# Attention normalisers for a whole tile in one PSUM bank, handed to the rows of each head through DRAM (linear attention and RWKV channel mix, 8 cores of a Trainium2)

## What was changed

- A table `ks32` holds the sum of keys once more, but 32 columns wide for each chunk; two of its columns are not zero, one for each head of the chunk. Chunk `c` writes to the 32 partitions from `32 * (c % 4)` of bank 7, chunks `c` and `c + 4` add up there, and so one bank holds the 16 normalisers of a tile. The eight products (`n_b`) stand together behind the first chunk of `k_b`.
- ScalarE does one logarithm and one exponential on the whole bank (`n_rows`).
- The queue of SyncE stores 16 rows of 512 float32 to DRAM in four DMAs and loads each of them back to 64 partitions, 16 DMAs for a tile (`rc_rows`). Four slots receive the eight chunks: two are those of before, two are those of `h2tok`.
- VectorE's `q_norm` of chunks 0 to 2 stands behind chunks 5 to 7 of `k_b`, the five others behind them all, ahead of `out_of`.
- Without the products of 128 columns in between, the chunks of `k_b` and `q_b` go round three banks in plain order. The first tile keeps the old way. Its constants are got by `norm_const`.

```diff
--- before.py
+++ after.py
...
@@ -55,6 +55,7 @@
     cols_h = nc.dram_tensor("cols", [128, 40], F32, kind="ExternalInput").ap()
     bo_h = nc.dram_tensor("bo", [D], F32, kind="ExternalInput").ap()
     rsd_h = nc.dram_tensor("rsd", [S], F32).ap()
+    rcd_h = nc.dram_tensor("rcd", [128, TT], F32).ap()
     xsv = x_h.rearrange("(n p) d -> p n d", p=128)
     xtv = xt_h.rearrange("(c p) t -> p c t", p=128)
     osv = out_h.rearrange("(n p) d -> p n d", p=128)
@@ -106,9 +107,9 @@
         boB = e(nc.sbuf_tensor("boB", [128, D], F32))
         rB = e(nc.sbuf_tensor("rB", [128, TT], F32))
         junk = e(nc.sbuf_tensor("junk", [128, 2, D], BF16))
-        idn = e(nc.sbuf_tensor("idn", [128, 128], BF16))
+        RIM = region("RIM", 512)
+        idn, maskbd = RIM[:, 0:128], RIM[:, 128:256]
         ones = e(nc.sbuf_tensor("ones", [128, 128], BF16))
-        maskbd = e(nc.sbuf_tensor("maskbd", [128, 128], BF16))
         cols = e(nc.sbuf_tensor("colsb", [128, 40], F32))
         bkc, bqf, bvc = cols[:, 0:8], cols[:, 8:16], cols[:, 16:24]
         murc, mukc = cols[:, 24:32], cols[:, 32:40]
...
@@ -175,6 +177,13 @@
         h2tok = RKB.rearrange("p (n d) -> p n d", n=2)
         rcp = f32(RKA).rearrange("p (n t) -> p n t", n=2)
 
+
+
+        ks32 = RIM.rearrange("p (c f) -> p c f", c=NCH)
+        rcN = f32(RRW)
+
+        rcp2 = f32(RKB).rearrange("p (n t) -> p n t", n=2)
+
         PS = e(nc.psum_tensor("PS", [128, 4096], F32))
 
         def bank(b):
@@ -184,6 +193,15 @@
             return PS[:, k * 1024:(k + 1) * 1024]
 
         kvP = PS[:, 3072:4096]
+
+        def rc_slot(c):
+            return (rcp if c % 4 < 2 else rcp2)[:, c % 2, :]
+
+        def q_bank(i, c):
+            return 4 + (16 * (i - 1) + c) % 3
+
+        def k_bank(i, c):
+            return 4 + (16 * i + 8 + c) % 3
 
         def xslot(n):
             return X[:, n % 8, :]
@@ -449,41 +467,51 @@
                         pe.wait_ge(sem["qr"], 7 + c)
                     else:
                         pe.wait_ge(sem["nl"], 7)
-                elif c == 1:
-                    pe.wait_ge(sem["kr"], 8 * (i - 1))
                 else:
-                    pe.wait_ge(sem["nl"], 8 * i - 1 + c // 2)
-                q_chunk(i, c, 4 + c % 3)
+                    pe.wait_ge(sem["kr"], 8 * (i - 2) + c + 6)
+                q_chunk(i, c, q_bank(i, c))
 
             def k_b(i, c):
                 if c == 0:
                     pe.wait_ge(sem["xk"], 8 * (i + 1))
                     if i == 0:
                         pe.wait_ge(sem["wfl"], 64)
-                if i + 1 < NT:
-                    if c < 2:
-                        pe.wait_ge(sem["qr"], 8 * (i + 1) + 6 + 2 * c)
-                    else:
-                        pe.wait_ge(sem["nl"], 8 * (i + 1) + c - 1)
-                elif c >= 3:
+                if c >= 3:
                     pe.wait_ge(sem["kr"], 8 * i + c - 2)
+                elif i + 1 < NT:
+                    pe.wait_ge(sem["qr"], 8 * (i + 1) + c + 6)
                 else:
-                    pe.wait_ge(sem["nl"], 8 * (i + 1))
                     pe.wait_ge(sem["kr"], 8 * i)
-                b = 4 + (2 * c + 2) % 3
                 for kd in range(NCH):
-                    ins = pe.matmul(bank(b), WF[:, kd, c * 128:(c + 1) * 128],
+                    ins = pe.matmul(bank(k_bank(i, c)),
+                                    WF[:, kd, c * 128:(c + 1) * 128],
                                     xk[:, kd, :],
                                     start=(kd == 0), stop=(kd == NCH - 1))
                 ins.then_inc(sem["pkf"], 1)
 
-            def n_b(i, c):
-
-                if c == 0:
-                    pe.wait_ge(sem["qr"], 8 * i + 7)
+            def norm_const():
+                pe.wait_ge(sem["nl"], 8)
+                pe.wait_ge(sem["ks32"], 4)
+                for c in range(NCH):
+                    g = 32 * (c % 4)
+                    ins = pe.matmul(bank(7)[g:g + 32, 0:1], ks32[:, c, :],
+                                    ones[:, 0:1], start=(c < 4),
+                                    stop=(c >= 4), skip_group_check=True)
+                ins.then_inc(sem["pcN"], 1)
+
+            def n_b(i):
+
+                pe.wait_ge(sem["qr"], 8 * (i + 1))
+                if i == 1:
+                    pe.wait_ge(sem["cN"], 1)
                 else:
-                    pe.wait_ge(sem["kr"], 8 * (i - 1) + c)
-                n_chunk(i, c, 4 + (2 * c + 3) % 3)
+                    pe.wait_ge(sem["nlc"], i - 1)
+                for c in range(NCH):
+                    g = 32 * (c % 4)
+                    ins = pe.matmul(bank(7)[g:g + 32, :], ks32[:, c, :],
+                                    qn[:, c, :], start=(c < 4),
+                                    stop=(c >= 4), skip_group_check=True)
+                ins.then_inc(sem["pnc"], 1)
 
             def r_b(i, s):
                 if s == 0:
@@ -503,6 +531,8 @@
             for i in range(NT):
                 for s in range(NSUB):
                     o_b(i, s)
+                    if i == 0 and s == 0:
+                        norm_const()
                 if i == 0:
                     for c in range(NCH):
                         q_b(1, c)
@@ -516,8 +546,8 @@
                         v_b(i - 1, s)
                 for c in range(NCH):
                     k_b(i, c)
-                    if i + 1 < NT:
-                        n_b(i + 1, c)
+                    if c == 0 and i + 1 < NT:
+                        n_b(i + 1)
                 for s in range(NSUB):
                     r_b(i, s)
             for s in range(NSUB):
@@ -676,10 +706,15 @@
                             OP.mult, OP.add).then_inc(sem["cB"], 1)
 
             def q_norm(i, c):
-                v.wait_ge(sem["rcp"], 8 * i + c + 1)
-                v.wait_ge(sem["pn"], 8 * i + c + 1)
+                if i == 0:
+                    v.wait_ge(sem["rcp"], c + 1)
+                    v.wait_ge(sem["pn"], c + 1)
+                else:
+                    v.wait_ge(sem["rcl%d" % (c % 4)],
+                              32 * (2 * (i - 1) + c // 4 + 1))
                 v.scalar_tensor_tensor(qn[:, c, :], qn[:, c, :], EPS,
-                                       rcp[:, c % 2, :], OP.add, OP.mult
+                                       rcp[:, c % 2, :] if i == 0
+                                       else rc_slot(c), OP.add, OP.mult
                                        ).then_inc(sem["qn"], 1)
 
             for c in range(NCH):
@@ -687,6 +722,18 @@
                 v.tensor_copy(WO[:, c, :], pair(c % 2)
                               ).then_inc(sem["Mev"], 1)
                 q_norm(0, c)
+
+            v.wait_ge(sem["fold"], 24)
+            v.wait_ge(sem["ksbd"], 1)
+            v.memset(ks32[:, :, :], 0.0).then_inc(sem["ksz"], 1)
+            v.wait_ge(sem["ksz"], 1)
+            for k in range(2):
+                for a in range(2):
+                    hs = slice(64 * a, 64 * a + 64)
+                    v.tensor_copy(ks32[hs, 4 * k:4 * k + 4,
+                                       2 * k + a:2 * k + a + 1],
+                                  kcol[hs, 4 * k:4 * k + 4].unsqueeze(2)
+                                  ).then_inc(sem["ks32"], 1)
 
 
             def y_out(i, s):
...
@@ -804,6 +851,10 @@
 
             for i in range(NT):
                 y_out(i, 0)
+                if i == 0:
+                    v.wait_ge(sem["pcN"], 1)
+                    v.tensor_scalar(cN[:, :], bank(7)[:, 0:1], EPS, EPS,
+                                    OP.mult, OP.add).then_inc(sem["cN"], 1)
                 y_out(i, 1)
                 x2_of(i, 0)
                 y_out(i, 2)
@@ -856,11 +907,12 @@
                     kr_of(i, c)
                     if c > 0:
                         ks_of(i, c - 1)
-                        if i + 1 < NT:
-                            q_norm(i + 1, c - 1)
+                        if i + 1 < NT and c >= 5:
+                            q_norm(i + 1, c - 5)
+                ks_of(i, 7)
                 if i + 1 < NT:
-                    q_norm(i + 1, 7)
-                ks_of(i, 7)
+                    for c in range(3, NCH):
+                        q_norm(i + 1, c)
                 if i > 0:
                     for s in range(NSUB):
                         out_of(i - 1, s)
@@ -970,6 +1022,20 @@
                 sc.activation(qn[:, c, :], bank(b), AF.Relu,
                               bias=bqF[:, c:c + 1]).then_inc(sem["qr"], 1)
 
+            def n_rows(i):
+                sc.wait_ge(sem["pnc"], i)
+                if i == 1:
+                    sc.wait_ge(sem["cN"], 1)
+
+                    sc.wait_ge(sem["pn"], 8)
+                else:
+                    sc.wait_ge(sem["rcs"], 64 * (i - 1))
+                sc.activation(rcN, bank(7), AF.Ln, bias=cN[:, 0:1]
+                              ).then_inc(sem["nlc"], 1)
+                sc.wait_ge(sem["nlc"], i)
+                sc.activation(rcN, rcN, AF.Exp, scale=-1.0
```

(41 more changed lines are left out.)

## The computation

```python
def reference(x, ...):                      # x: (8, 8192, 1024) float32
    # layer norms without scale or shift, H = 16 heads of 64, F = 64
    q, k, v = heads(ln(x) @ Wq), heads(ln(x) @ Wk), heads(ln(x) @ Wv)
    qp = relu(einsum('bhsd,hdf->bhsf', q, rw)) + EPS
    kp = relu(einsum('bhsd,hdf->bhsf', k, rw)) + EPS
    kv = einsum('bhsf,bhsd->bhfd', kp, v)
    qkv = einsum('bhsf,bhfd->bhsd', qp, kv)
    norm = einsum('bhsf,bhf->bhs', qp, kp.sum(axis=2))
    x = x + ln((qkv / (norm[..., None] + EPS)) @ Wo + bo)
    h = ln(x); prev = shift_by_one_token(h)
    r = sigmoid((mu_r * h + (1 - mu_r) * prev) @ W_r)
    k_act = square(relu((mu_k * h + (1 - mu_k) * prev) @ W_k))
    return x + ln(r * (k_act @ W_v))
```

## Baseline

| what | value |
|---|---|
| time, median of 3 runs | 1716.37 us (1713.07 to 1717.05) |
| time of the profiled execution | 1713.64 us |
| span of its slowest core, that of the page | 1711.9 us (all cores 1700.2 to 1711.9) |
| mean granted TensorE clock of the cores | 0.989 to 0.994 |
| busy share of the span: PE, DVE, ACT, POOL | 95%, 59%, 55%, 20% |
| PE busy in each stretch of 100 us from 700 to 1600 us | 99.47 to 99.53 us, clock 1.00 |
| chain that ended last: PE, DMA, DVE | 88%, 4%, 2% |
| longest wait of PE after 500 us | 8.6 us in 2 waits, `k_b` for `xk_half` (L779) |
| DMA, stretch of `k_b` in one tile (1024.8 to 1040.3 us) | busy share 0.48, 69 GB/s |

### Profiler output for the unedited kernel

The page is one execution under the profiler, slowest core; times in us unless marked ns, Lnnn a source line. Parts: engine busy times, 40 slices in busy tenths (PEclk is TensorE's granted clock), DMA queues, the critical chain, the costliest instruction groups (busy, mean ns, idle before and its releaser), DMA issues.

```text
span 1711.9 us, 25242 instructions; the slowest of 8 cores (1700.2 to 1711.9 us)
## 1 busy us (share of the span) xinstructions
PE 1629.9 (95%) x7901; PEld 762.1 (45%) x8060; DVE 1018.1 (59%) x1439; ACT 935.2 (55%) x1620; POOL 338.5 (20%) x220
## 2 busy tenths in 40 slices
PE   2899999998999899999999999999999999999986
PEld 1445444443444344444444444444444444444433
DVE  4644443332324758677586776866768667686683
ACT  3545443332323557666576675756657567575553
POOL 1333443333324210110201101012010120101000
PEclk9999999998999999999999999999999999999998
DMA  9898879779651302432424324244242442423212
GB/s 251 187 261 126 179 141 127 139 113 117 147 86 32 56 7 50 130 87 67 130 50 130 99 56 132 47 129 116 43 132 44 130 126 39 128 42 123 99 26 98
DMA packets 148018, 180.74 MB, mean 106 GB/s; under 512 B 81072, under 2 KB 113840, under 8 KB 147888
## 3 DMA queue, kind: packets, MB, share of 16 engines
q1 hardware_dynamic: 110688, 138.75, 27.2%
q0 software_dynamic: 37200, 40.38, 19.7%
HBM read 168.58 MB, written 33.59 MB: 118 GB/s over the span
## 4 chain that ended last, share of the span: by engine, by line
PE 88%; DMA 4%; DVE 2%; issue 2%; ACT 2%; SPq 0%; DVEq 0%; POOL 0%; ACTq 0%; POOLq 0%
PE PS L237 60%; PE PS L475 12%; PE PS L341 12%; DMA RT<-xt 2%; DMA RX<-x 2%; PE PS L348 2%; PE PS L268 1%; DVE RV L788 1%; ACT junk L1011 1%; DVE RV L779 0%; ACT junk L997 0%; DVE RYF L737 0%; PE PS L410 0%; SPq L1222 0%; DVE RYF L572 0%
## 5 line engine op out<-in xcount | busy, mean ns | idle before, releaser
L475 PE MATMUL PS<-RV,RST 128*128 128x512 bf16 x1002 | 241.4, 382 | 11.6 <-DVE RV L779 8.6
L237 PE MATMUL PS<-RW,RT 128*128 128x512 bf16 x993 | 234.2, 387 | 13.8 <-DMA RT<-xt 10.4
L572 DVE SCALAR_TENSOR_TENSOR RYF<-PS,rstd,RKB 128x1024 bf16<-128x1024 f32 x64 | 82.1, 1283 | 273.2 <-PE PS L237 268.5
L237 PE MATMUL PS<-RV,RT 128*128 128x512 bf16 x1001 | 229.9, 379 | 3.2 <-DVE RV L546 2.1
L921 ACT ACTIVATE RYF<-PS,rstd 128x1024 bf16<-128x1024 f32 x64 | 71.2, 1113 | 286.0 <-PE PS L237 276.9
L237 PE MATMUL PS<-RWC,RW 128*128 128x512 bf16 x1004 | 222.6, 379 | 1.7 <-DVE RYF L737 0.7
L237 PE MATMUL PS<-RST,RV 128*128 128x512 bf16 x1004 | 222.4, 379 | 1.1
L237 PE MATMUL PS<-RWO,RT 128*128 128x512 bf16 x988 | 219.1, 379 | 1.1
L341 PE MATMUL PS<-RT,RWQ 128*128 128x512 bf16 x940 | 209.7, 379 | 1.1
L706 DVE TENSOR_TENSOR RYF<-PS,boB 128x1024 f32<-128x1024 f32 x64 | 78.4, 1225 | 214.5 <-PE PS L237 211.1
L1134 POOL TENSOR_TENSOR RKA<-RKA,RYF 128x1024 f32<-128x1024 f32 x64 | 141.9, 2217 | 290.2 <-DVE RYF L580 273.1
(11 more groups left out here) (115 smaller groups left out, 1914.2 us busy)
## 6 DMA issues: line engine op xcount, KB each, us to landing
RX<-x SPq DMA_DIRECT2D x128, 512.0 KB, 8.5
out<-RYF SPq DMA_DIRECT2D x64, 512.0 KB, 6.4
RT<-xt POOLq DMA_DIRECT2D x62, 512.0 KB, 10.4
RST<-wkT SPq DMA_DIRECT2D x8, 512.0 KB, 15.4
RST<-wvT SPq DMA_DIRECT2D x8, 512.0 KB, 24.5
RST<-wqT SPq DMA_DIRECT2D x8, 512.0 KB, 28.0
RST<-wo SPq DMA_DIRECT2D x8, 512.0 KB, 20.7
rB<-rsd SPq DMA_DIRECT2D x16, 256.0 KB, 3.4
```

The costliest lines, as they stand in the source:

```text
L237: ins = pe.matmul(p[:, half * 512:(half + 1) * 512], lhs(kd), rhs(kd, half), start=(kd == 0), stop=(kd == NCH - 1))
L475: ins = pe.matmul(bank(b), WF[:, kd, c * 128:(c + 1) * 128], xk[:, kd, :], start=(kd == 0), stop=(kd == NCH - 1))
L572: v.scalar_tensor_tensor(KP[:, u % KPR, :], pair(pair_no("K", u)), rstd[:, u:u + 1], bkB[:, :], OP.mult, OP.add).then_inc(sem["kst"], 1)
```

## Expected

TensorE, busy 99.5% at full clock, was taken as the bound. Over 15 tiles, 1.29 us less each gave 19.4 us; less an estimated 0.2 us a tile, about 16 us remained: 1700 us, between 1695 and 1714.

## On the chip

The edit cost 3.1% of the run time.

The changed kernel takes 1770.93 us, 3.1% more than before (ratio 1.0309, interval 1.027 to 1.0347, against 1717.28 us of the kernel before). The profiled execution took 1772.16 us; its slowest core spans 1770.5 us, its fastest 1724.6 us.

The account below looks back on a forecast made before the run.

Parts of the forecast that it names:

- TensorE's saving: Eight normaliser products a tile: two passes, 0.43 us instead of 1.72, so 1.29 us less a tile, 19.4 us over 15 tiles.
- the switches and the weight loads: Around the eight normaliser products on TensorE: an estimated 0.2 us a tile taken off the gain, leaving about 16 us.
- the four groups of output partitions run at once: Condition for the normaliser products on 32 columns: if it holds, eight take two passes, 0.43 us.
- The length of the detour: Normalisers over DRAM: exponential ends near 1029.5, last multiply near 1045 to 1047 against 1042.9 before, ahead of the projection.
- The slack: Result stores before the next eviction: they move 2 to 4 us later; no wait expected, or tenths.
- the link: Result stores land 6.4 us after issue, just ahead of the next eviction at 1057.9, which needs their slot.
- The counter-case: Four groups run one after another, saving nothing; mode changes and late stores cost 0.3 us a tile: 1721 us; slower 0.08.
- The rival that added DMA work costs in itself: Posed with the experiments, not the prediction: added DMA bytes and queue entries slow the rest; 1755 us or more; no chance given.

## Afterwards

### Why the prediction was wrong

The forecast was 1700 us, faster; the kernel took 1770.93 us, 3.1% slower.

**The main cause.** The finishing of the tile before and its stores stand behind the last multiply on VectorE and behind the sixteen row loads on SyncE's queue. The detour of the normalisers over DRAM (stored by rows, loaded back to 64 partitions each) made that last multiply about ten microseconds late (12.5 us after the start of the gate, against 2.6), the store of the slot landed late, and the eviction of the next projection (VectorE's copy out of PSUM), which reuses that slot, waited for it; TensorE stopped for up to 5.2 us a tile, 45.1 us in 14 stops on the slowest core. With two of the four stores of a tile taken from a constant tile (those rows of the output are then wrong), so that the slot was free, and all else left in place, the kernel took 1702.6 us, 0.6% less than the kernel before. With nothing of the change but a finish held back by about 8 us, the kernel before took 1768.7 us, 3.1% more. Both directions are thus shown.

**TensorE's saving: right.** The products of 32 columns were to take 0.43 us a tile instead of 1.72. The forecast was 1.29 us a tile less 0.2 us for the switches and the weight loads, so 1.09. The trace shows 0.55 us for eight products instead of 1.72, and the 15 tiles without stops took 17.0 us less, 1.13 us each. That the four groups of output partitions run at once was an assumption. The trace bears it out: a product of 32 columns lasts 0.38 us, as one of 128 does, and all eight were through in 0.61 us. The Trainium skill states such a gain in "TensorE: Matmul & The Clock Gate", section "Measured speedup vs the span model" (2.38 times for three column groups of 32); here it is 3.1 times with four groups, two rounds and weight loads between.

**The length of the detour: the step that failed.** It was put together as about 3.4 us for the row stores, 3.4 us for the first loads and one more load behind each slot that comes free, with the last multiply done 5 to 8 us after the start of the gate. It was done 12.5 us after it. Two terms were too small. From the end of the exponential to the first load the forecast had 3.4 us and the trace 7.5 (1062.5 to 1070.0); from the first load to the end of the last multiply it had 12 to 14 us and the trace 15.4. In the tile looked at, the row stores were issued from 1063.17 and the first load only at 1070.02, so they took 6.9 us:

```profile
1063.17 2.12 SPq L1327 DMA_DIRECT2D rcd<-RRW  x4
1070.02 2.37 SPq L1338 DMA_DIRECT2D RKA<-rcd  x4
...
1078.59 2.47 SPq L1338 DMA_DIRECT2D RKB<-rcd  x4
...
1059.21 1.55 POOL L1181 DMA_DIRECT2D RT<-xt  x2 [36.91 <-PE PS L359]
```

The last line goes with it: 1 MB of transposed `x` had been put on the DMA engines 4 us earlier. With that load moved behind the row stores, the wait for them fell from 4.3 to 1.1 us a tile, though the kernel then took 1793.1 us, because the load ran among the row loads instead. Then the sixteen loads went out at about 0.6 us each (2.37 us for four), one queue after all, so from 1070.02 to 1081.06, and the last landed 3.7 us later. The sum priced the landing of a transfer and left out what its issue costs sixteen times over, and it assumed for the row stores that no other load was in front of them. What the slots cost was small: 14.2 us of waiting in 12 tiles. The time taken for the landing of one load was about right (3.2 to 3.6 us at the median).

**The slack: seen and not carried through.** The forecast named the link, the stores that must land "just ahead" of the next eviction, and gave them 2 to 4 us of delay. They had 4.6 us of room before (issued at 1046.89, 6.4 us to landing, the eviction at 1057.91), and against the start of the gate the store moved by 9.5 us. Past the room each microsecond of delay is one in each of 14 tiles. The counter-case was priced at 0.3 us a tile, 1721 us, though nothing in the rows held a longer detour to that size. The same arithmetic with 9.5 us instead of 2 to 4 puts the eviction some 5 us late. In the tile looked at it was some 7 us late, as the store took 8.6 us to land; TensorE had another 1.9 us of room in its second pair of banks, and stopped for 5.2. The mean of the 14 stops is 3.2 us, and cores differ (21.4 us in total on one, 45.1 on the slowest).

**What was not in the sum: the clock after a stop.** The slowest core lost 65.6 us in the 15 tiles (1121.2 against 1055.6 us without stops), of which 45.1 are waits; a core with shorter stops lost 30.3 us, of which 24.7 are waits. After a stop of 5.22 us the granted clock was 0.82 in the mean of the next 8.5 us and 32 matmuls took 1.5 us longer. On the slowest core nine of the 14 stops were followed by matmuls slowed by 1.5 to 2.9 us, 17.7 us in all; the other five, up to 2.35 us long, cost only themselves. Some 3 us of its loss stay open.

**What was not in the sum: the table.** Four copies of 64 by 4 elements were taken for nothing. They lasted 2.06 us each and stopped TensorE for 5.6 to 7.3 us once, beside four multiplies of GpSimd that had just begun:

```profile
568.36 8.41 POOL L1214 TENSOR_TENSOR RW<-RW,rB 128x1024 bf16<-128x1024 bf16 x4 [4.65 <-DVE RT L715]
...
568.47 8.33 DVE L733 CAST RIM<-kcol 64x4 bf16<-64x4 f32 x4
```

The stretch that holds them, from the first tile's second-pass queries to its first keys, grew by 9 to 11 us on every core, so that of the 17.0 us saved later about half was lost here. With the table built ahead of the multiplies, the copies took 0.17 us each and the stretch came back to within about 2 us; the time fell to 1697.0 us with the stores' source changed as well. Without the two waits that the forecast missed the kernel thus comes close to the forecast's 1700 us.

**The rival that added DMA work costs in itself** does not hold: with nothing sent over DRAM the kernel took 1702.9 us, with all of it sent but the slot free 1702.6 us. What is left open: how the detour splits exactly between issue and landing, since no run put the loads on a second queue.

### What to carry to other kernels

- When work is moved onto a queue or an engine that works in order, look at what stands behind it, not only at whether the moved work is in time for its own reader. Here the multiplies were in time, and the stores behind them were not. Write the slack of each thing behind it in microseconds, and compare it with the new delay.
- Price a chain of small transfers by issue and by landing: sixteen of them at 0.6 us are 10 us before the last one starts, and other transfers on the same engines come on top. The kernel before with the suspected thing made late by hand is a cheap test of slack, and can be run before the change is built.
- In a kernel bound by TensorE count a stop with its own length in every tile, and look at the matmuls behind it: here nine of 14 stops had slower matmuls after them, which added 17.7 us to 45.1.

### What the runs showed of the hardware

- Eight products of 128 by 32 by 512, on four groups of output partitions, between products of full width: 0.55 us with both switches, against 1.72 us at 128 columns. Their eight weight loads together took 0.12 us.
- Small VectorE copies behind a stream of GpSimd multiplies lasted as long as those: four copies in 8.33 us beside four multiplies in 8.41 us, and 0.17 us each where GpSimd was idle. The Trainium skill describes this in "SBUF — State Buffer", section "Who interferes with whom": a cast of VectorE whose operands allow a two-port mode and an instruction of GpSimd need the same pair of ports, and the later one blocks for the whole of the other. The four equal steps in this trace agree with it.
- Transfers of two queues delayed each other, whichever came first: row stores behind a load of 1 MB took 6.9 us (2.8 us without it), and with the order turned the row loads landed in 5.0 us instead of 3.4. The Trainium skill says in "DMA: Bandwidth & Descriptors", section "Issuing engines are not separate DMA queues", that DMAs of all issuing engines run interleaved on the same 16 engines; the trace agrees. It adds that the time to initiate is usually small beside the transfer. For one load that holds here, 0.6 us of issue against 3.4 us to landing; sixteen in a row on one queue were 10 us of issue.
- The clock after a stop: full after a stop of 0.96 us, mean 0.82 after one of 5.22 us and mean 0.69 after one of 3.24 us in the kernel with the late finish, so that length alone does not tell how much was lost.
